# Splitting each o product of the loop's turns into two products of 64 rows

### Which function is being tuned?

```python
# x: (64, 64, 512) float32; each layer: x = x + layer(x)
base = einsum('bsi,oi->bso', x, W_base)              # L0
z = einsum('bsj,brj->bsr', einsum('bsi,ji->bsj', x, Wt), A[idx0])
l = einsum('bsr,bor->bso', z, B_w[idx0])
x = x + base + einsum('bso,po->bsp', l, Wp) * scaling[idx0]
x = x + einsum('btd,od->bto', x, W) + einsum('btr,bor->bto',
        einsum('btd,brd->btr', x, A1[idx1]), B1[idx1] * s1[idx1])   # L1
x = x + einsum('bct,bcd->bdt', x, weights2[idx2])    # L2, tokens
x = x + einsum('bct,bcd->bdt', x, weights3[idx3])    # L3, tokens
```

### What does the change do?

In the six turns that call `outputs`, each product of 128 rows becomes two of 64 rows, one on each half of the array's rows. Rows 0 to 63 of one pair and rows 64 to 127 of its neighbour are issued in turn, into the banks of the two pairs; the remaining halves follow in a second pass, and only then is a bank finished. The order is: first halves of pairs 0 and 1, first halves of 2 and 3, second halves of 1 and 0, second halves of 3 and 2. The first and last quads keep their own code. ScalarE and VectorE wait for the pairs' new counts, and their work on pair 2 moves to the start of the next turn.

```diff
+        def o_count(i, u):
+
+            return QUAD * i + u + 1 if isinstance(i, int) and i in (-1, 0, QUADS - 1) else QUAD * i + u // 2 * 2 + 2
...
-                wait(act, o_done, QUAD * (i - 1) + u + 1)
+                wait(act, o_done, o_count(i - 1, u))
...
-            def turn(i, more=True):
+            def turn(i, more=True, behind=True):
                 if more:
                     copy_p(i + 1)
+                if behind:
+                    copy_out(i - 1, 2)
+                    high_y(i, 2)
                 high_y(i, 3)
                 copy_z(i, o_ps[0] if more else y_ps[:, 0, :])
                 if more:
                     high_y(i + 1, 0)
                     copy_out(i, 0)
                     high_y(i + 1, 1)
-                    copy_out(i, 2)
-                    high_y(i + 1, 2)
...
-            def turn(i, ahead=True, more=True):
+            def turn(i, ahead=True, more=True, behind=True):
                 copy_out(i - 1, 3)
+                if behind:
+                    low_y(i, 2)
                 low_y(i, 3)
...
                     low_y(i + 1, 1)
-                    low_y(i + 1, 2)
...
+            def apply_halves(i, two, closes, ready=None):
+
+                for k in range(KC):
+                    for a, g in ((0, 0), (0, 1), (1, 0)):
+                        ends = k == KC - 1 and a == 1
+                        if ends and ready is not None:
+                            ready()
+                        for half in range(2):
+                            u, of = two[half], slice(SEQ * half, SEQ * half + SEQ)
+                            last = mm(o_ps[u][:, :], yy[u][of, k, a, :], g01[of, g, k, :], False, ends and closes)
+                            if ends:
+                                last.then_inc(o_done if closes else o_half, 1)
+
             def outputs(i, ready=None):
 
-                for u in range(QUAD):
-                    apply(i, u, behind_v=True, ready=ready if u == QUAD - 1 else None)
+                for u in (0, 2):
+                    for n in range(2):
+                        pe.wait_ge(yl_set, QUAD * i + u + n + 1)
+                    apply_halves(i, (u, u + 1), False)
+                for u in (0, 2):
+                    pe.wait_ge(o_half, QUAD * (i - 1) + u + 2)
+                    apply_halves(i, (u + 1, u), True, ready if u == 2 else None)
```

More of the change, by code:

```diff
@@ L181, in build @@
         o_done, o_set, o_set_dve = sem("o_done"), sem("o_set"), sem("o_set_dve")
+        o_half = sem("o_half")
         o_out = [sem(f"o_out{h}") for h in range(2)]
@@ L490, in copy_out @@
                 if by is None:
-                    act.wait_ge(o_done, QUAD * i + u + 1)
+                    act.wait_ge(o_done, o_count(i, u))
                 else:
@@ L532, in _ @@
                 copy_out(0, u, by=2 * QUAD)
-            turn(1)
+            turn(1, behind=False)
             with act.Fori(2, QUADS - 1) as i:
@@ L705, in low_y @@
                 dve.wait_ge(yh_set, QUAD * i + u + 1)
-                wait(dve, o_done, QUAD * (i - 1) + u + 1)
+                wait(dve, o_done, o_count(i - 1, u))
                 nc.vector.tensor_tensor(yy[u][:, :, 1, :], y_all[u][:, :, :],
@@ L741, in copy_out @@
                 if by is None:
-                    dve.wait_ge(o_done, QUAD * i + u + 1)
+                    dve.wait_ge(o_done, o_count(i, u))
                 else:
```

### Where does the old version spend its time?

How to read it: one execution, slowest core, us unless ns; L and a number is a source line. 1 busy time by engine, 2 the same in 40 slices (tenths; PEclk the granted TensorE clock), 3 DMA queues, 4 the chain that set the end, 5 groups by cost and what they waited for, 6 DMA issues and landing times.

```text
span 167.7 us, 6406 instructions
## 1 busy us (share of the span) xinstructions
PE 160.4 (96%) x2361; PEld 124.6 (74%) x2361; DVE 92.5 (55%) x221; ACT 47.1 (28%) x90; POOL 82.4 (49%) x194
## 2 busy tenths in 40 slices
PE   5999999999999579999999999999999999999993
PEld 5778748758785458887888687788778887887683
DVE  5678766789794383348444851673387345333011
ACT  3134215481324202330332042221412330322110
POOL 3518675475467447806772675467258007600000
PEclk9999999999999999999999999999999999999999
DMA  4999920149137968408743833493268311433113
GB/s 152 313 349 334 318 70 27 66 161 327 50 108 251 325 224 245 150 22 265 238 149 116 271 129 141 139 311 127 81 237 263 125 66 65 125 125 125 66 63 125
DMA packets 17916, 28.69 MB, mean 171 GB/s; under 512 B 3497, under 2 KB 5929, under 8 KB 17897
## 3 DMA queue, kind: packets, MB, share of 16 engines
q1 hardware_dynamic: 15584, 23.21, 40.9%
q0 software_dynamic: 2304, 5.25, 10.5%
q10 hardware_dynamic: 8, 0.00, 0.0%
HBM read 18.75 MB, written 9.70 MB: 170 GB/s over the span
## 4 chain that ended last, share of the span: by engine, by line
PE 96%; issue 2%; POOL 0%; ACT 0%; POOLq 0%
PE o_ps L837 69%; PE y_ps L837 21%; PE o_ps L882 2%; PE y_ps L917 1%; PE y_ps L850 1%; PE y_ps L890 1%; PE y_ps L896 0%; PE y_ps L930 0%; PE y_ps L961 0%; ACT o_sb L541 0%; POOL ident L332 0%; PE y_ps L899 0%; POOL ident L328 0%; POOL lane L329 0%; POOL owner L330 0%
## 5 line engine op out<-in xcount | busy, mean ns | idle before, releaser
L837 PE MATMUL o_ps<-g,yy 128*128 128x512 f32 (+1 forms) x384 | 89.1, 390 | 0.0
L837 PEld LDWEIGHTS o_ps<-g,yy 128*128 128x128 f32 x384 | 70.5, 188 | 20.4 <-issue 5.3
L365 POOL COPY u_sel<-u_tab 128x64 f32 x128 | 29.5, 251 | 34.4 <-PE o_ps L837 26.7
L344 POOL DMA_INDIRECT w_all<-in_L_cond_weights_dram,w_rows x32 | 32.3, 1009 | 12.6 <-issue 9.2
L708 DVE TENSOR_TENSOR yy<-y_all,yy 128x512 fp32r<-128x512 f32 x32 | 22.0, 692 | 27.1 <-ACT yy L464 26.9
L464 ACT ACTIVATE yy<-y_all 128x512 fp32r<-128x512 f32 x32 | 20.1, 629 | 52.2 <-PE o_ps L837 47.4
L747 DVE COPY o_sb<-o_ps 128x512 f32<-128x512 f32 x15 | 10.4, 691 | 22.4 <-PE o_ps L837 22.4
L701 DVE COPY y_all<-y_ps 128x512 f32<-128x512 f32 x32 | 19.9, 682 | 4.9 <-PE y_ps L837 4.9
L353 POOL DMA_INDIRECT v_sel<-v_table,v_rows x16 | 15.3, 957 | 10.2 <-PE o_ps L837 5.0
L837 PE MATMUL y_ps<-p_now,x_raw 64*64 64x64 f32 x1024 | 17.0, 220 | 0.0
L837 PEld LDWEIGHTS y_ps<-p_now,x_raw 64*64 64x64 f32 x1024 | 15.8, 135 | 1.2 <-issue 0.5
(11 more groups left out here) (118 smaller groups left out, 108.7 us busy)
## 6 DMA issues: line engine op xcount, KB each, us to landing
x_raw<-in_x_dram SPq DMA_DIRECT2D x16, 512.0 KB, 4.4
out_dram<-o_sb SPq DMA_DIRECT2D x14, 512.0 KB, 3.2
w_sb<-in_L_cond_W_dram SPq DMA_DIRECT2D x4, 256.0 KB, 4.2
wb_sb<-in_L_cond_W_base_dram SPq DMA_DIRECT2D x4, 256.0 KB, 5.8
wp_sb<-in_L_cond_Wp_dram SPq DMA_DIRECT2D x2, 512.0 KB, 6.4
wt_sb<-in_L_cond_Wt_dram SPq DMA_DIRECT2D x1, 1024.0 KB, 9.9
v_table<-v_tab SPq DMA_DIRECT2D x4, 256.0 KB, 2.5
out_dram<-o_sb SPq DMA_DIRECT2D x3, 256.0 KB, 2.0
```

Of the source, the lines that this page charges most:

```text
L344: pool.indirect_dma_start(out=w3_all[:, j, :], out_offset=None, in_=w3_flat, in_offset=bass.IndirectOffsetOnAxis(ap=w3_rows[:, j:j + 1], a ...
L365: nc.gpsimd.tensor_copy(u_sel[2 * h + u][:, :, b, RANK * part:RANK * part + RANK], u_tab[:, :, bass.ds(e, 1), :].rearrange("p k a r -> p k ...
L837: return nc.tensor.matmul(dst, lhsT, rhs, start=start, stop=stop)
```

### What were the times without the change?

| what | value |
|---|---|
| median of 3 runs | 172.27 us |
| the profiled execution's own time | 169.71 us |
| span of its trace | 167.7 us |
| TensorE matmul busy | 160.4 us (96%) |
| VectorE / ScalarE / GpSimd busy | 92.5 / 47.1 / 82.4 us |
| granted TensorE clock | 1.0 |
| o products `o_ps<-g,yy` with `y` | 89.1 us busy |

### What happened to the run time?

Run time went up by 1.0%.

The changed kernel takes 1.0102 times the time of the kernel before, interval [1.0071, 1.0133]: with the 172.27 us of before that is some 174.0 us, where 169.7 us were forecast. The medians of all 40 runs of each kernel, 172.52 us before and 172.24 us after, do not show it: the times scatter from 169 to 178 us, the longer ones with a lower granted clock (0.98 to 0.99 in the changed kernel), and the ratio compares only the runs of either kernel that are not slowed in this way. The profiled execution of the changed kernel took 174.08 us, its span is 172.1 us.

What follows compares the result with a forecast made beforehand. TensorE was taken to bound the loop, its 48 o products filling 11.2 of 15.7 us a turn. Saving 9 ns each, 0.43 us a turn, 2.6 us over six turns, took 172.3 to 169.7 us, range 167.0 to 174.0.

Steps and rivals of the forecast that it cites:

- That TensorE bounds the loop and the other engines take next to nothing back: Loop turns: matmuls follow without a gap, o products fill 11.2 of 15.7 us; ScalarE's extra copy and rounding fit by a quarter microsecond.
- That the two halves run side by side: O products of six turns: 24 + 24 products of 64 rows on either half, streaming taking as long as before.
- The rival by which they share a path and a pair costs 250 ns: O products: halves share weights or writing two banks, 250 instead of 230 ns, 5.8 us lost, 178 us; slower by over 1%: 0.22.
- That side by side they hide 9 of some 24 ns of fixed cost per product: O products of six turns: 9 ns saved each, 0.43 us a turn, 2.6 us in all, of at most 6.9 us.
- The rival that the fixed part belongs to each half: O products: each half's own chain of loads and products carries the fixed part, nothing won, 172.3 us; within 1%: 0.28.
- the sum: Six turns with changed o products: 9 ns a product, 0.43 us a turn, 2.6 us in all, giving 169.7 us.

### Why was the prediction wrong?

The main cause of the measured outcome is the length of TensorE's code. With each product split in two, the loop holds 96 more instructions (48 products and 48 loads), and its first run now passes a point of the program at which TensorE stops once, for 1.19 us, in the middle of the mix (128 small products, "passes", with no wait among them). From the start of the mix to the next step it is 3.54 us, instead of 2.03 us with whole products and all else as in the changed kernel: the stop costs 1.5 us. The turns themselves win nothing, and the new order of the other engines costs some 0.5 us more over the loop. Together that is 2.0 us, where the measured 1.02% of 172.27 us is 1.8 us, with an interval from 1.2 to 2.3.

The two profiled executions of the unaltered changed kernel took 174.08 and 173.38 us, above the median of its 40 runs, 172.24 us. That the shorter runs have the stop too is not shown by a trace of one; it is inferred, because the stop keeps to a place of the program and its size fits the ratio.

- **That TensorE bounds the loop and the other engines take next to nothing back.** Right for the copy of z: it ends 2.90 us into a turn's burst of small products, and its reader, the add of v, starts at 3.54, where 3.2 and 3.48 had been reckoned. A small part was missed: with the new order of ScalarE and VectorE the reduction, 64 small products that give z, took 1.40 us in the loop's first turn and 1.14 to 1.16 in later ones, against 1.10 in the kernel before. With the new order and whole products it took the same (1.40, then 1.14 to 1.17). That is 0.3 us once and some 0.05 us a turn.
- **That the two halves run side by side.** Right, in full: 96 products of 64 rows took 11.20 us, 48 of 128 rows 11.22. The rival by which they share a path and a pair costs 250 ns, 178 us in all, is out. It was the only way to slower that the forecast named, so the outcome, slower by 1%, came by none of its ways.
- **That side by side they hide 9 of some 24 ns of fixed cost per product.** This step failed; the hidden part measures nothing. With the products of one half left out of the loop, the 48 that were left, all on the same 64 rows with no neighbour, took 11.17 us, as long as 96 on both halves. A pair's pace is the pace of one half's own chain of products, (11.17 - 0.39) / 47 = 229 ns, and that is the pace of whole products, 230 ns. The forecast had read the hiding from the mix on four tiles, 2.10 us for 128 passes, but it had no time of such passes on one tile to set against it. The rival that the fixed part belongs to each half, so that nothing is won, was the right one for the turns. The size of the fixed part was not tried: the rounded rows allow 15 to 32 ns, not 15 to 24, and no run has half products of another width.
- **What the sum left out.** It counted what the instructions do and not how many there are; a cost of 96 more in the loop was put at nothing, without a reason. The evidence for the code's length: the stop comes behind pass 108 of 128 in two looks at the changed kernel; with 16 more instructions ahead of the loop it comes behind pass 100; and the kernel before, with whole products and only 64 idle instructions more ahead of its loop, gets a stop of 1.04 us behind pass 125. That fits one count to a pass: 48 passes' worth less in the loop and 32 more ahead of it, 108 + 48 - 32 = 124. Without the 32 the kernel before would reach the point at 156, while its turn ends 144 products after the mix begins (128 of the mix, 16 of the add of v): it jumps back before. It has no stop there, and neither have the changed kernel with whole products and the one with one half alone, whose loops are as short. Later turns run the same code without a stop.

That TensorE waits there for instructions is the reading that fits all this; no record names the wait. The view of the transfers between 77 and 80.4 us of the changed kernel shows a load of instructions just ahead of the stop (packets, MB, share):

```profile
q8 instruction: 1, 0.02, 2.2%
```

In the whole run this queue moved 11 packets with 0.18 MB, before 10 with 0.16: pieces of 16 KB, and one more of them. The Trainium skill states in "Advanced Engine Details and Errata", section "ISA Cache", that instructions are cached in lines of 16 KB, 256 instructions; the packets of this trace have that size. What stays open is what fills the stop. By its packet's record the piece had landed at 78.97 us, and TensorE stopped only at 79.23 and went on at 80.42. In the other three looks with a stop a piece had likewise landed 0.04 to 0.23 us before it began, so the stop is not the wait for that piece to land. Nor does a piece alone make a stop: in the kernel before one landed at 77.31 us, in the same turn of the loop, and TensorE went on. The kernel before with 64 instructions more has the stop with 10 packets, too, so the eleventh is not needed for it.

The stop ahead of the loop is no part of the cause that a trace shows. The profile does not say what it waits for. Its two pieces together are 2.88 us in the kernel before and 3.81 us in the kernel before with 64 instructions more; with the new order it is 1.84 to 3.89 us in five looks, 3.79 with whole products.

The Trainium skill, "TensorE: Matmul & The Clock Gate", section "The mechanism", has it that tiles overlap, and under "What overlaps and what doesn't" that a weight load overlaps with products in flight only when its row group differs. The first agrees with the trace, 96 half products in 11.20 us. The second does not, and the measurement decides: in the kernel with one half alone all loads go to the same 64 rows, and 48 loads are busy for 8.75 us of a stretch of 11.10 us that products fill, by their records, to the last. The same section also lets a load go ahead when it goes to the background weight buffer, which would fit. So the loads were beside the products already, and two row groups had nothing more of them to hide.

### What carries over to other kernels?

Splitting a product over halves of the array that are both kept busy anyway buys nothing where one half's chain keeps the pace of the whole, as here with 229 against 230 ns; a run with one half left out tells. Count the instructions as well as their work: 96 more in a loop carried its first run over a point where TensorE stopped, and cost 1.5 us of 170, once. A stop in a list of matmuls with no wait inside, in the first run through a loop and never again, is to be suspected as a matter of the code's length, and a few idle instructions ahead of it tell: here 16 of them moved it by 8 passes of two instructions.

### What did the runs show of the hardware that was not expected?

A tuned kernel can stand a few instructions away from a stop: 64 idle ones put it into the kernel before, 1.04 us long. And an idle TensorE can pay twice. In the changed kernel, after the 3.89 us without work ahead of the loop, the granted clock fell to its lower level, 1.2 of 2.4 GHz; the add of v then took 1.93 us instead of 1.11 and the o products behind it 11.99 instead of 11.20 (stretch and its length; busy us and counts by engine; the clock is third from the end):

```profile
57.90:61.80 3.90, 0.07 (x4) 0.00 (x0) 3.26 (x12) 0.00 (x0) 1.51 (x7) 1.00 0.99 294
61.90:65.40 3.50, 3.50 (x24) 1.61 (x26) 0.00 (x0) 0.00 (x0) 0.97 (x1) 0.52 0.25 95
65.50:75.00 9.50, 9.50 (x86) 9.31 (x84) 1.25 (x3) 1.64 (x3) 6.19 (x13) 1.00 0.23 71
```

The profiled run of the kernel before had two shorter stops there, 1.80 and 1.08 us, and its clock stayed at 1.0. The length of the stop alone does not tell: in the changed kernel with 16 instructions more ahead of the loop, the clock fell behind a stop of 1.84 us, and the reduction took 1.70 us and the mix 3.02, each at a mean clock near 0.6:

```profile
57.63 1.70 PE L844 MATMUL o_ps<-y_all,u_sel 128*32 128x64 f32 x64 [1.84 <-issue]
59.26 3.02 PE L844 MATMUL y_ps<-p_now,x_raw 64*64 64x64 f32 x128
```
